# A graph network kernel: source scores picked with heads outside, blocks inside, before the sum over blocks

### What is the reference?

```python
def _gat_conv(x, src, dst, W, a_src, a_dst, b, n_nodes):
    h = (x @ W).reshape(n_nodes, Hh, Cc)
    e_src = jnp.einsum('nhc,hc->nh', h, a_src)
    e_dst = jnp.einsum('nhc,hc->nh', h, a_dst)
    e = jax.nn.leaky_relu(e_src[src] + e_dst[dst], 0.2)
    m = jax.lax.stop_gradient(jax.ops.segment_max(e, dst, num_segments=n_nodes))
    ex = jnp.exp(e - m[dst])
    denom = jax.ops.segment_sum(ex, dst, num_segments=n_nodes)
    alpha = ex / (denom[dst] + 1e-16)
    out = jax.ops.segment_sum(h[src] * alpha[:, :, None], dst, num_segments=n_nodes)
    return out.reshape(n_nodes, Hh * Cc) + b
```

### Which lines change?

The 100 scores of a lane are written head by head (4 heads x 25 blocks) instead of block by block (25 blocks x 4 heads) into the copy that is split into `parts_a`. So PSUM and the products hold, for every tile, 25 elements of one head next to each other. The multiplication takes `OHK` repeated along the head dimension, which is now the middle one, and the reduction reads each run of 25 elements at stride one instead of at stride four.

```diff
                     for half in range(2):
                         ins = v.tensor_tensor(
-                            part[:, half * 4 * B * H:(half + 1) * 4 * B * H].rearrange("p (m h) -> p m h", h=H),
-                            ps[:, at + half, 0:4 * B * H].rearrange("p (m h) -> p m h", h=H),
-                            OHK[:, RING[k], half * 4 * B:(half + 1) * 4 * B].unsqueeze(2).to_broadcast([P, 4 * B, H]), ALU.mult)
+                            part[:, half * 4 * B * H:(half + 1) * 4 * B * H].rearrange("p (u h b) -> p u h b", h=H, b=B),
+                            ps[:, at + half, 0:4 * B * H].rearrange("p (u h b) -> p u h b", h=H, b=B),
+                            OHK[:, RING[k], half * 4 * B:(half + 1) * 4 * B].rearrange("p (u b) -> p u b", b=B)
+                            .unsqueeze(2).to_broadcast([P, 4, H, B]), ALU.mult)
                     ins.then_inc(s_prd, 1)
                     dve.wait_ge(s_prd, i * SPU + (PRE + k + 1))
                     order.mark(v.tensor_reduce(ES[:, bass.ds((i * SPU + k) * (U * H), U * H)].rearrange("p (u h) -> p u h", h=H),
-                                               part.rearrange("p (u b h) -> p u h b", b=B, h=H), AX.X, ALU.add))
+                                               part.rearrange("p (u h b) -> p u h b", b=B, h=H), AX.X, ALU.add))
...
                 v.memset(AM[:, :, T:TX], 0.0)
-                L(v.tensor_copy(left[:, 0:B * H], ESN[:, :]))
+                turned = left[:, 0:B * H].rearrange("p (h b) -> p b h", b=B)
+                L(v.tensor_copy(turned, ESN3))
```

### What did one profiled run look like?

One profiled execution on the slowest core, in us unless ns is written; L12 is line 12 of the kernel. 1 busy time (PEld: TensorE's weight loads), 2 busy tenths in 40 slices (PEclk: granted clock), 3 DMA queues, 4 the chain that ended last, 5 costly groups with the idle time before them and its releaser, 6 DMA issues.

```text
span 9062.5 us, 100415 instructions
## 1 busy us (share of the span) xinstructions
PE 4749.6 (52%) x25143; PEld 3317.6 (37%) x25143; DVE 5163.4 (57%) x11213; ACT 946.6 (10%) x1713; POOL 5598.7 (62%) x5361
## 2 busy tenths in 40 slices
PE   0452100555775775775774566656665675234344
PEld 0452100444444443443443544454445443122223
DVE  7763100435775445445446977797779778433335
ACT  0010000001222001001001022202220221000001
POOL 3877777777772774774771077406750675577772
PEclk9755555556777666666666577757875777555556
DMA  1000001001332332332331233223322233333332
GB/s 41 2 2 2 6 2 14 10 2 45 97 97 53 101 101 70 102 101 71 102 101 42 62 95 98 62 79 87 98 70 79 82 98 75 90 101 101 101 101 51
DMA packets 301437, 611.11 MB, mean 67 GB/s; under 512 B 114686, under 2 KB 153031, under 8 KB 301383
## 3 DMA queue, kind: packets, MB, share of 16 engines
q0 software_dynamic: 231360, 523.37, 22.7%
q1 hardware_dynamic: 70023, 87.10, 3.1%
HBM read 575.57 MB, written 33.61 MB: 67 GB/s over the span
## 4 chain that ended last, share of the span: by engine, by line
POOL 55%; issue 25%; DVE 10%; PE 4%; DMA 3%; DVEq 1%; POOLq 0%; ACT 0%; ACTq 0%; SPq 0%
POOL G L461 38%; POOL records_src L440 7%; POOL records_dst L440 5%; POOL HY L461 5%; PE ps L636 2%; DVE G L1332 2%; DMA G<-node_table,rows 2%; PE ps L692 1%; DVE HY L1324 1%; DVE OHK L1321 1%; PE ps L628 1%; DVE st L1418 0%; DMA node_table<-HY 0%; DVE st L1410 0%; DMA G<-score_table,rows 0%
## 5 line engine op out<-in xcount | busy, mean ns | idle before, releaser
L461 POOL DMA_INDIRECT G<-node_table,rows x3080 | 3130.5, 1016 | 2361.7 <-ACT rows L812 1102.6
L695 PE MATMUL ps<-HY,OHA 128*128 128x264 f32 (+1 forms) x4400 | 1833.1, 565 | 1468.3 <-DVE HY L1176 807.0
L1195 DVE TENSOR_TENSOR acc<-acc,ps 128x256 f32 (+2 forms) x3520 | 1489.4, 423 | 1134.1 <-PE ps L692 956.3
L695 PEld LDWEIGHTS ps<-HY,OHA 128*128 128x128 f32 x4400 | 1085.9, 270 | 2020.5 <-DVE HY L1176 950.3
L692 PE MATMUL ps<-G,OHA 128*128 128x256 f32 x2640 | 1214.8, 610 | 558.7 <-DMA G<-node_table,rows 523.4
L692 PEld LDWEIGHTS ps<-G,OHA 128*128 128x128 f32 x2640 | 713.9, 299 | 1058.7 <-DVE acc L1195 678.6
L1180 DVE TENSOR_TENSOR HY<-G,EX 128x512 f32<-128x512 f32 x880 | 608.4, 691 | 444.7 <-DMA G<-node_table,rows 414.0
L440 POOL DMA_INDIRECT records_src<-stage,idx x425 | 611.9, 1440 | 143.8 <-issue 121.9
L461 POOL DMA_INDIRECT G<-node_table_scaled,rows x440 | 461.8, 1049 | 255.3 <-issue 133.7
L440 POOL DMA_INDIRECT records_dst<-stage,idx x425 | 512.9, 1207 | 143.9 <-issue 121.9
L1176 DVE TENSOR_TENSOR HY<-HY,G 128x514 f32<-128x514 f32 x220 | 153.1, 696 | 677.1 <-DMA HY<-relation_table,rows 677.1
(11 more groups left out here) (340 smaller groups left out, 6212.7 us busy)
## 6 DMA issues: line engine op xcount, KB each, us to landing
G<-node_table,rows POOLq DMA_INDIRECT x3080, 2.7
OHA<-source_low_rows SPq DMA_DIRECT2D x165, 256.0 KB, 3.2
node_table<-HY SPq DMA_DIRECT2D x7, 3200.0 KB, 13.4
G<-score_table,rows POOLq DMA_INDIRECT x440, 2.3
G<-node_table_scaled,rows POOLq DMA_INDIRECT x440, 2.8
HY<-relation_table,rows POOLq DMA_INDIRECT x440, 2.8
records_src<-stage,idx POOLq DMA_INDIRECT x425, 2.6
records_dst<-stage,idx POOLq DMA_INDIRECT x425, 2.5
```

What stands on the lines that cost most here:

```text
L461: pool.indirect_dma_start(out=d_(k), out_offset=None, in_=t_, in_offset=bass.IndirectOffsetOnAxis(ap=rows[:, k, c_:c_ + 1], axis=0)).then_ ...
L695: last = nc.tensor.matmul(ps[:, bank, 0:w], OH[:, s, :], M[:, s, 0:w], start=True, stop=True)
L1195: ins = v.tensor_tensor(part, part, ps[:, k % BANKS[kind], 0:w], ALU.add)
```

### What were the times without the change?

| what | us |
|---|---|
| median of 3 runs | 9064.6 (9056.43 to 9066.8) |
| profiled execution, its time | 9064.27 |
| profiled execution, its span | 9062.5 |
| DVE busy over the span | 5163.4 (57%) |
| PE busy over the span | 4749.6 (52%) |
| POOL busy over the span | 5598.7 (62%) |
| DVE busy / PE busy in the stretch 4985 to 5210 us | 209.39 / 135.63 |

### What was predicted before the run?

DVE was taken to bound the spread: 165 groups, each 0.588 us shorter through the contiguous reduction, give 97 us, so 9064.6 - 97 = 8968 us. Range 8954 to 8988 us; faster 0.95, same 0.03, slower 0.02.

### What happened to the run time?

The edit saved 1.0% of the run time.

The kernel after takes 8965.7 us (median of 4 runs, 8963.93 to 8967.42), beside 9062.15 us before (median of 4, 9056.43 to 9066.8). The ratio is 0.9895, 95% interval 0.9883 to 0.9907: faster by 96 us, 1.1%. The spans of the profiled executions went from 9062.5 to 8962.2 us.

What follows compares the result with a forecast made beforehand.

Steps and rivals of the forecast that it cites:

- Which engine sets the pace of the spread: In the spread, DVE sets the pace: a group takes 3.35 us, TensorE needs 2.18 us and waits 1.16 us.
- The main cause and its size: Spread's reduction of 800 elements: 1573 ns at stride four, about 985 ns contiguous, 588 ns less per group.
- What the stride costs for each element: Reduction at stride four: 1.78 ns an element after 150 ns fixed, like line 1671's 1.77; contiguous 0.96 to 1.04.
- The multiplications keep their time: Spread's multiplications: same element count, 566 ns as before, since line 1020 reads PSUM in runs of 25 at the usual price.
- The strongest way to slower: Spread: reduction keeps its time, both multiplications reach 1.77 ns an element, 0.29 us more each, 9161 us; slower 0.02.
- The turned copy: Strided copy of 100 scores, three times in all: well under 1 us.
- TensorE keeps up: Spread: TensorE's 2.18 us still fit the 2.76 us group; slack some 0.5 us, late matmul results may lose a little.

### Why was the prediction right?

The main cause of the 96 us is the reduction over the 25 blocks in the spread, the loop that brings the source scores to the edges in 165 groups of 8 edge tiles (55 in each of three attention steps): read at a stride of four f32 it took 1573 ns, contiguous it takes 986, 165 times on the engine that sets the pace.

**Which engine sets the pace of the spread.** Said: DVE, so each nanosecond saved on it in a group comes off the kernel. Right: 97.5 us fewer between the first and the last reduction, and the whole kernel 96 us faster (9062.15 to 8965.7 us).

**The main cause and its size.** Said: reading at a stride of four f32 costs the sum over 25 blocks 1573 ns, and contiguous it would take about 985 ns, a price taken from another contiguous reduction (596 ns for 425 elements) and the other DVE work. Measured: 986 ns. Shown to be the cause by the kernel after with only the reduction's stride put back: the reduction took 1570 ns and the whole kernel 9079.42 us beside a kernel before of 9078.28 us, ratio 1.0002.

**What the stride costs for each element.** Said: 1.78 ns against 1.04, as an instruction near the end of the kernel that walks at stride four in one of its reads and in its write takes 1.77 ns each. Right at stride four, but this one price did not say why. With the reduction made to read at stride two (8 bytes) it took 986 ns, no more than at stride one; at stride four with the products stored in bf16 (also 8 bytes) 986 ns; at stride three (12 bytes) 1154 ns for 750 elements, which is 1.34 ns each after 150 ns fixed. (The fixed part is an estimate: 596 ns for 425 contiguous elements and 986 for 800 give 1.04 ns an element and 154 ns beside.) All fit a reduction that takes the larger of 1.04 ns for each read and about 1.78 ns for each first touch of another 16 bytes. The Trainium skill states such a rule in SBUF — State Buffer, in its note on SBUF cachelines: lines of 16 bytes, and two hits in one for full bandwidth; the runs at strides one to four agree with it. The same note says that f32 can be strided up to four for free. There the measurement decides: stride four cost 1570 ns where stride one cost 986.

**The multiplications keep their time.** Said: 566 ns with the repeated operand in the middle of the pattern, since another multiplication reads PSUM in runs of 25 at the usual price. Measured: 565 ns. The strongest way to slower, multiplications at stride-four price (9161 us), did not come, because the change keeps every long stream of them contiguous. It is a real price all the same: when the turn was made in the multiplication's write (100 bytes apart) instead of in the small table of scores, each multiplication took 835 ns, and of the 97 us that the reduction saves 18 were left.

**The turned copy.** Said: the copy of 100 scores that now writes them head by head takes well under 1 us for all three attention steps. Measured: 311 ns each, where the straight copy took 203, so 0.3 us in all.

**TensorE keeps up.** Said: its 2.18 us of matmuls still fit in a group of 2.76 us with some 0.5 us to spare, and a little might be lost to late results. The group took 2.77 us, and DVE's wait for PSUM in the whole run grew from 5.0 to 5.6 us. But the step took TensorE's time as fixed, which failed, without touching the sum: many groups of matmuls now take 1.25 us, as the granted clock in the stretch from 5000 to 5100 us rose from 0.50 to 0.74. In those groups TensorE then waits some 1.5 us for DVE, where it waited 1.16 before; in the groups that still take 2.18 us it waits 0.5 to 0.6, as said. None of the 96 us comes from the clock: TensorE was waiting for DVE before and after.

### What carries over to other kernels?

Compare the time per element of an instruction with that of others of the same engine: the reduction's 1.97 ns beside the 1.2 to 1.4 of contiguous work is a finding, and a nearly equal price elsewhere, on an access with the same stride, says what it is. Then ask how many of the engine's consecutive elements share 16 bytes; the cure can be a layout, a stride of two, or a narrower type. Turn the data where it is smallest: here once in a table of 100 elements a lane for each attention step (0.1 us more), and not in the 800 products of each of its 55 groups (0.5 us more each).

### What did the runs show of the hardware that was not expected?

- Strides of f32 in a DVE reduction over SBUF: one and two 1.04 ns an element, three 1.34, four 1.78 (each after 150 ns fixed). A DVE write 100 bytes apart: 1.71. An instruction with one read and the write both at stride four takes 1.77 (2984 ns for 1600 elements): the two prices do not add up.
- A faster DVE gave TensorE a faster clock. In the stretch from 5000 to 5100 us the granted clock was 0.50, the lower level of 1.2 GHz, in every kernel whose group took longer, up to the one with the reduction at 1154 ns, and 0.74 on average in the three whose reduction took 986 ns with multiplications at 566. There whole groups run at either level, and a few in between (1.5 to 1.8 us) change level on the way. The timeline of TensorE in the kernel after:

```profile
5087.23 1.25 PE L570 MATMUL ps<-parts_a,HY 128*128 128x100 bf16 x24 [1.12 <-DVE HY L1324]
5089.99 1.25 PE L570 MATMUL ps<-parts_a,HY 128*128 128x100 bf16 x24 [1.51 <-DVE HY L1324]
5092.68 2.18 PE L570 MATMUL ps<-parts_a,HY 128*128 128x100 bf16 x24 [1.44 <-DVE HY L1324]
5095.44 2.18 PE L570 MATMUL ps<-parts_a,HY 128*128 128x100 bf16 x24 [0.58 <-DVE HY L1324]
```

  The same 24 matmuls take 1.25 or 2.18 us, and start 2.7 to 2.8 us after those before them either way. What exactly raises the clock was not tried further, as it costs and gives nothing here.
